# Gated cross-attention and quantised feed-forward: the constant row built from column sums, Gram products on GpSimd, and a new order of the work

**Profiler page.** The page is one execution under the profiler, slowest core; times in us unless marked ns, Lnnn a source line. Parts: engine busy times, 40 slices in busy tenths (PEclk is TensorE's granted clock), DMA queues, the critical chain, the costliest instruction groups (busy, mean ns, idle before and its releaser), DMA issues.

```text
span 361.8 us, 6566 instructions
## 1 busy us (share of the span) xinstructions
PE 349.2 (97%) x2360; PEld 237.2 (66%) x2360; DVE 323.6 (89%) x618; ACT 287.1 (79%) x493; POOL 148.9 (41%) x202
## 2 busy tenths in 40 slices
PE   8989989999999998999999999999999999999995
PEld 2656767887886885554434444444548888888884
DVE  3599999999999978999996967988779999999996
ACT  1376879889886975879789898989799999999520
POOL 2645578778789791069637246540000000000000
PEclk9899999999999999999999999999999999999999
DMA  7999998576312363767679992300292999995226
GB/s 225 371 407 403 395 322 280 200 221 224 119 18 101 119 218 130 321 261 311 285 296 364 339 402 97 111 5 3 101 391 84 361 419 423 427 423 220 89 117 234
DMA packets 25843, 88.97 MB, mean 246 GB/s; under 512 B 2449, under 2 KB 14225, under 8 KB 17362
## 3 DMA queue, kind: packets, MB, share of 16 engines
q1 hardware_dynamic: 25152, 88.09, 64.0%
q10 hardware_dynamic: 658, 0.46, 0.5%
HBM read 57.08 MB, written 31.46 MB: 245 GB/s over the span
## 4 chain that ended last, share of the span: by engine, by line
PE 63%; DVE 19%; ACT 8%; POOL 5%; issue 4%; DVEq 0%; ACTq 0%; POOLq 0%
PE PS L1565 20%; PE PS L1520 15%; PE PS L1395 6%; PE PS L1334 6%; DVE hmax L1112 6%; ACT ring L767 5%; PE PS L1518 4%; PE PS L1319 3%; DVE hmax L897 2%; PE PS L1376 2%; PE PS L1343 2%; DVE ring L1081 2%; PE PS L1355 2%; POOL ring L533 2%; POOL w1q L535 1%
## 5 line engine op out<-in xcount | busy, mean ns | idle before, releaser
L747 ACT ACTIVATE ring<-PS,bias,sc 128x512 f32<-128x512 f32 x128 | 98.9, 779 | 16.5 <-PE PS L1518 4.5
L1112 DVE TENSOR_REDUCE hmax<-ring 128x1 f32<-128x2048 f32 x30 | 66.5, 2271 | 2.7 <-ACT ring L747 2.7
L767 ACT ACTIVATE ring<-ring,sc 128x2048 int16<-128x2048 f32 x29 | 55.6, 1987 | 0.0
L1520 PE MATMUL PS<-mid,w1q 128*128 128x512 bf16 x256 | 55.4, 379 | 0.0
L1518 PE MATMUL PS<-mid,w1q 128*128 128x512 bf16 x244 | 53.7, 379 | 0.5 <-DVE mid L1099 0.5
L1520 PEld LDWEIGHTS PS<-mid,w1q 128*128 128x128 bf16 x256 | 25.0, 98 | 30.2
L1518 PEld LDWEIGHTS PS<-mid,w1q 128*128 128x128 bf16 x244 | 23.6, 98 | 28.8 <-ACT ring L747 0.9
L1565 PE MATMUL PS<-w2q,ring 128*128 128x256 f16 x336 | 39.0, 273 | 0.0
L1242 DVE SCALAR_TENSOR_TENSOR X<-PS,sc,X 128x512 f32<-128x512 f32 x48 | 35.6, 753 | 0.0
L1565 PEld LDWEIGHTS PS<-w2q,ring 128*128 128x128 f16 x336 | 32.9, 98 | 4.0
L1395 PEld LDWEIGHTS PS<-w2q,ring 128*128 128x128 f32 x256 | 29.2, 192 | 6.7 <-issue 6.7
(11 more groups left out here) (157 smaller groups left out, 634.6 us busy)
## 6 DMA issues: line engine op xcount, KB each, us to landing
spilled_hidden<-ring SPq DMA_DIRECT2D x20, 1024.0 KB, 4.5
ring<-spilled_hidden SPq DMA_DIRECT2D x20, 1024.0 KB, 8.7
ring<-in_ctxT SPq DMA_DIRECT2D x8, 1024.0 KB, 4.8
ring<-in_ctx SPq DMA_DIRECT2D x8, 896.0 KB, 9.1
X<-in_x SPq DMA_DIRECT2D x7, 1024.0 KB, 9.5
out<-X SPq DMA_DIRECT2D x7, 1024.0 KB, 9.3
ring<-in_w1T SPq DMA_DIRECT2D x4, 1024.0 KB, 13.1
ring<-in_w2T SPq DMA_DIRECT2D x8, 512.0 KB, 3.5
```

The source lines that it names most:

```text
L747: nc.scalar.activation(ring[:, s * CH + c, (h % CH) * N:(h % CH + 1) * N], PS[:, hidden_bank(s, h), :], ACT.Gelu, scale=SC1, bias=bias1[:, ...
L767: nc.scalar.activation(ring16[:, s * CH + c, 0:CW], ring[:, s * CH + c, :], ACT.Copy, scale=ISH).then_inc(hy_done, n)
L1112: V.tensor_reduce(hmax[:, bass.ds(CH * g + c, 1)], ring[:, s * CH + c, :], AX.X, ALU.max, apply_absolute_value=True).then_inc(hm_done, 1)
L1520: mm = nc.tensor.matmul(hidden.rearrange("p (i t w) -> p i t w", i=NT, t=NT), w, turned_block(g, k), start=(k == 0), stop=(k == NH - 1))
```

**Old kernel.**

- median of 3 runs: 363.52 us (363.42 to 363.9)
- span of the profiled execution: 361.8 us
- busy in the span: TensorE matmuls: 349.2 us (97%)
- VectorE: 323.6 us (89%)
- ScalarE: 287.1 us (79%)
- GpSimd: 148.9 us (41%)
- granted TensorE clock from 66.41 to 79.86 us: 1.00 of full speed

**Computes.**

```python
def _channel_attention(qm, km, vm, scale):          # 4 heads of 128 channels
    scores = jnp.einsum('bhdn,bhen->bhde', qh, kh) * scale
    attn = jax.nn.softmax(scores, axis=-1)
    out = jnp.einsum('bhde,bhen->bhdn', attn, vh)
    return out.transpose(0, 3, 1, 2).reshape(b, n, c)
...
att_global = _channel_attention(q * wqg + bqg, k * wkg + bkg, v * wvg + bvg, scale)
att_local = _channel_attention(q * wql + bql, k * wkl + bkl, v * wvl + bvl, scale)
return 2.0 * (att_global + att_local) * wp + bp
...
x = x + jnp.tanh(g_xattn[0]) * _L0_xattn_ref(_layernorm(x, axis=-1), ctx_1024, ctx_1024, ...)
x = x + jnp.tanh(g_ffn[0]) * _L0_ffn_ref(_layernorm(x, axis=-1), ...)   # quantise, w1, gelu, quantise, w2
```

**Patch.**

- The value biases come as two more spread rows, copied to SBUF once (`bvr`). Per head VectorE multiplies the scaled exponentials of both kinds with them, sums over both and over the columns and adds the output bias: one column of 128 sums (`ccol`). Four transposes of that column, broadcast over 128 columns, give the constant row in PSUM, and ScalarE copies it to SBUF. The copies of the turned blocks and the 16 matmuls with the value bias are gone.
- ScalarE copies the Gram matrix to SBUF, and GpSimd multiplies it with the weights; before, VectorE did it from PSUM.
- GpSimd scales the exponentials in two instructions over four blocks each, instead of eight.
- From the third image on, TensorE makes the sums of the keys ahead of the Gram matrix. ScalarE's squares of the image before move ahead of the Gram copy; GpSimd's key rows move ahead of the row statistics; VectorE's column products come after the new constants, and its largest square after the value weights. Two of its weight maxima move.

```diff
@@ -109,18 +110,18 @@
         L_sb = cut(P)
         first_row = cut(P)
         c_sb = cut(D)
-        row_vectors = sq_sb[0:1, 0:3, :].rearrange("p i d -> p (i d)")
+        row_vectors = sq_sb[0:1, :, :].rearrange("p i d -> p (i d)")
         ones = cut(P)
         w_stage = flat[:, 2 * CH * CW:]
         w2f = w2q[:, :].bitcast(F32)
-        Tn_sb = w2f[:, 0:1024].rearrange("p (j e) -> p j e", e=P)
+        G_sb = w2f[:, 0:512].rearrange("p (a h e) -> p a h e", a=2, h=2)
         W2o = w2f[:, 1024:2048].rearrange("p (j e) -> p j e", e=P)
         M_sb = [w2f[:, 2048 + 512 * m:2560 + 512 * m].rearrange("p (h e) -> p h e", h=NH) for m in range(2)]
-        bvb = w2f[:, 3072:4096].rearrange("p (j r) -> p j r", r=P)
+        bvr = w2f[:, 3072:4096].rearrange("p (g h e) -> p g h e", g=2, h=NH)
         Rh = mid[:, 0:512]
         rowc = mid[:, 512:1024]
         ksum = mid[:, 1024:1536].rearrange("p (h e) -> p h e", h=NH)
-        bpt = mid[:, 1536:2048]
+        weighed = mid[:, 1536:2048].bitcast(BF16).rearrange("p (h g e) -> p h g e", h=NH, g=2)
         S_sb = mid[:, 2048:3072].rearrange("p (j e) -> p j e", e=P)
         xqT = mid[:, :].bitcast(BF16).rearrange("p (s k n) -> p s k n", s=SLOTS, k=NH)
         xqB = mid[:, :].bitcast(BF16).rearrange("p (s t m) -> p s t m", s=SLOTS, t=NT)
...
@@ -505,14 +508,24 @@
                 pool.wait_ge(kc_done, b - 1)
                 nc.gpsimd.tensor_tensor(Rh[0:64, :], Rh[0:64, :], rowc[0:64, :], ALU.mult).then_inc(rh_done, 1)
+            def products(b):
+
+                pool.wait_ge(copied_g, b)
+                pool.wait_ge(exp_done, 8 * b)
+                for g in range(2):
+                    nc.gpsimd.tensor_tensor(S_sb[:, NH * g:NH * g + NH, :].rearrange("p (a h) e -> p a h e", a=2), G_sb,
+                                            W2o[:, NH * g:NH * g + NH, :].rearrange("p (a h) e -> p a h e", a=2),
+                                            ALU.mult).then_inc(gw_done, 1)
+
             def weighted(b):
                 pool.wait_ge(rz_done, b + 1)
                 nc.gpsimd.tensor_tensor(rw[:, :], rZ[:, :], wp2[:, :], ALU.mult).then_inc(rw_done, 1)
                 pool.wait_ge(rw_done, b + 1)
-                for j in range(2 * NH):
-                    nc.gpsimd.tensor_scalar(E_sb[:, j, :], E_sb[:, j, :], rw[:, j:j + 1], 1.0,
-                                            ALU.mult, ALU.mult).then_inc(en_done, 1)
+                for g in range(2):
+                    E = E_sb[:, NH * g:NH * g + NH, :]
+                    factors = rw[:, NH * g:NH * g + NH].rearrange("p (h e) -> p h e", e=1).to_broadcast([P, NH, P])
+                    nc.gpsimd.tensor_tensor(E, E, factors, ALU.mult).then_inc(en_done, NH)
             def rstd_out(b):
                 if b < B - 1:
...
@@ -536,8 +549,14 @@
             pool.wait_ge(consts, 9)
             for b in range(-2, B + 1):
+                if 1 <= b < B - 1:
+                    key_rows(b + 1)
+                if b == 0:
+                    products(1)
                 if b + 2 < B:
                     rstd_x(b + 2)
+                if 1 <= b < B - 1:
+                    products(b + 1)
                 if b == B - 2:
                     pool.wait_ge(g_done, B - 1)
                     pool.wait_ge(ks_step, 3 * (B - 1))
...
@@ -546,8 +565,6 @@
                     for i in range(NT):
                         nc.gpsimd.tensor_scalar(y_first[:, i].rearrange("p k d -> p (k d)"), X[:, 0, i, :],
                                                 nmean[:, i:i + 1], rstd[:, i:i + 1], ALU.add, ALU.mult).then_inc(yf_done, 1)
-                if 1 <= b < B - 1:
-                    key_rows(b + 1)
                 if b + 2 < B:
                     key_sum(b + 2)
                 if 1 <= b < B - 1:
...
@@ -635,13 +652,11 @@
                     nc.scalar.activation(out[:, i, :], X[:, b, i, :], ACT.Square, bias=nmean[:, t:t + 1],
                                          accum_out=ssq[:, t:t + 1]).then_inc(sq_done, 1)
-            def weights_out(b):
-
-                act.wait_ge(t_done, b + 1)
-                wait(act, c_done, b)
-                for g in range(2):
-                    nc.scalar.activation(Tn_sb[:, NH * g:NH * g + NH, :], psT[:, NH * g:NH * g + NH, :],
-                                         ACT.Copy).then_inc(tn_done, 1)
+            def constant_row(b):
+
+                act.wait_ge(c_done, b + 1)
+                wait(act, o_done, 4 * b)
+                nc.scalar.activation(c_sb, psC, ACT.Copy).then_inc(row_done, 1)
             def key_copy(b):
...
@@ -649,6 +664,12 @@
                 act.wait_ge(r_done, b)
                 nc.scalar.activation(Rh[0:64, :], psK, ACT.Identity, scale=1.0, bias=acol[0:64, 64:65]).then_inc(kc_done, 1)
+            def gram_copy(b):
+
+                act.wait_ge(a_done, b + 1)
+                wait(act, gw_done, 2 * b)
+                nc.scalar.activation(G_sb, psG, ACT.Copy).then_inc(copied_g, 1)
+
             def left_rows(b):
                 act.wait_ge(aT_done, b + 1)
...
@@ -673,6 +695,7 @@
             def exponentials(b):
                 wait(act, t_done, b)
+                wait(act, weighed_done, 4 * b)
                 wait(act, rz_done, b)
                 for j in range(2 * NH):
                     act.wait_ge(s_done, 8 * b + j + 1)
...
@@ -695,34 +718,29 @@
                 for h in range(NH):
                     nc.scalar.activation(W2o[:, NH * g + h, :], PS[:, 2 + g, h * P:(h + 1) * P], ACT.Copy,
                                          scale=WQ[g][:, h:h + 1]).then_inc(scaled, 1)
+            for g, bank in enumerate((4, 7)):
+                act.wait_ge(spread_done, 3 + g)
+                nc.scalar.activation(bvr[:, g].rearrange("p h e -> p (h e)"), PS[:, bank, :], ACT.Copy).then_inc(scaled, 1)
             left_rows(0)
             normalise(1)
             exponentials(0)
-            for g in range(2):
-                nc.scalar.activation(bvb[:, NH * g:NH * g + NH, :],
-                                     BV[g].rearrange("p (h r) -> p h r", r=1).to_broadcast([P, NH, P]),
-                                     ACT.Copy).then_inc(scaled, 1)
-            act.wait_ge(spread_done, 3)
-            nc.scalar.activation(bpt, psC, ACT.Copy, scale=tg[:, 0:1]).then_inc(scaled, 1)
             for b in range(B):
-                weights_out(b)
                 if 1 <= b < B - 1:
                     key_copy(b + 1)
+                if b >= 1:
+                    squares(b - 1, range(NT if b < B - 1 else NT - 1))
                 if b + 1 < B:
+                    gram_copy(b + 1)
                     left_rows(b + 1)
                 local_out(b)
+                constant_row(b)
                 if b + 2 < B:
                     normalise(b + 2)
                 if b + 1 < B:
                     exponentials(b + 1)
-                if b == B - 2:
-                    squares(b, range(NT - 1))
-                elif b == B - 1:
-                    squares(b - 1, range(NT - 1, NT))
-                    quantise_last_w1()
-                    squares(b, range(NT))
-                else:
-                    squares(b, range(NT))
+            squares(B - 2, range(NT - 1, NT))
+            quantise_last_w1()
+            squares(B - 1, range(NT))
             nc.scalar.preload_act_table(ACT.Gelu)
             act.wait_ge(t_done, B)
             act.wait_ge(xT_done, 1)
...
@@ -922,16 +940,18 @@
                 for j in range(NH * g, NH * g + NH):
                     V.tensor_scalar(E_sb[:, j, :], E_sb[:, j, :], rw[:, j:j + 1], None, ALU.mult).then_inc(en_done, 1)
-            def constant_row(b):
-
-                dve.wait_ge(scaled, 2 * NH + 3)
-                dve.wait_ge(c_done, b + 1)
-                wait(dve, o_done, 4 * b)
-                V.tensor_tensor(c_sb, psC, bpt, ALU.add).then_inc(row_done, 1)
+            def constants(b):
+
+                dve.wait_ge(scaled, 2 * NH + 2)
+                dve.wait_ge(en_done, 8 * b + 8)
+                wait(dve, c_done, b)
+                for h in range(NH):
+                    V.tensor_tensor_reduce(weighed[:, h], E_sb.rearrange("p (g h) e -> p g h e", g=2)[:, :, h], bvr[:, :, h],
+                                           1.0, bpc[:, h:h + 1], ALU.mult, ALU.add, ccol[:, h:h + 1]).then_inc(weighed_done, 1)
             def value_weights(b):
-                dve.wait_ge(tn_done, 2 * b + 1)
+                dve.wait_ge(t_done, b + 1)
                 for h in range(NH):
                     dve.wait_ge(tl_done, NH * b + h + 1)
                     V.scalar_tensor_tensor(M_sb[b % 2][:, h, :], psT[:, h, :], WV[0][:, h:h + 1], M_sb[b % 2][:, h, :],
...
@@ -964,16 +985,17 @@
                     statistics(b + 2)
                 if b == B - 2:
                     w1_max(range(10, 16))
+                if b >= 1:
+                    constants(b)
                 if b + 1 < B:
                     columns(b + 1)
-                    products(b + 1)
+                if b == -1:
```

(78 more changed lines are left out.)

**Effect.** The kernel now needs 4.2% more time.

The changed kernel takes 378.81 us (median of 4 runs, 377.7 to 379.86) against 363.65 us: slower, ratio 1.0415 with a 95% interval of 1.0393 to 1.0437, or 15 us. The profiled execution has a span of 376.4 us against 361.8. From its page: busy times, and the granted clock of TensorE in 40 slices.

A forecast was written before the change was run, and what follows sets the result against it. A new loop through statistics, constants, columns and ScalarE was to bound the middle turns at 13.6 us. Losses of 0.4 us over four turns and about 0.5 in the second image gave 363.5 + 0.9, rounded up to 364.6 us (361.9 to 368.2).

The forecast's parts named there:

- TensorE is no longer the limit in the middle: Middle turns: eight constant products (1.99 us) leave TensorE, four transposes (about 0.45) come; no engine is over 13.45 us.
- 11.9 was said: Middle turn: TensorE's predicted need, 11.9 us, against 13.45 us in the kernel before.
- A new loop through statistics, constants, columns and ScalarE sets the turn, 13.6 us: Middle turns: from reciprocals to the next reciprocals 3.6 + 1.4 + 0.3 + 1.1 + 7.2 = 13.6 us, 0.1 over the present turn.
- 3.6 said: Middle turn: from the start of the reciprocals to the end of the last statistics, 3.6 us.
- 1.4 said: Middle turn: VectorE's four constants, reductions over 256 elements standing ahead of the columns, 1.4 us together.
- 8.3 said: Middle turn: ScalarE in order, two copies (1.1 us), then left rows, local weights, normalising and exponentials (7.2 us).
- The loss is 0.4 us over four turns and 0.5 in the second image: Four turns of the new loop cost 0.4 us; the second image, with two weight maxima, about 0.5 us.
- the sum: Whole kernel: 363.5 + 0.9 us, rounded up to 364.6 because GpSimd has little slack.
- the two weight maxima: Second image: two weight maxima on VectorE come into the loop as well, about 0.5 us.
- The last image keeps its distance, and GpSimd's weight rounding after it stays as it is: End of the loop: last image's distance and GpSimd's weight rounding behind it unchanged, so no loss was added there.
- The way to a faster kernel (cheaper reductions, turns of 13.0 us): Middle turns: cheaper reductions or copies leave GpSimd's and VectorE's 12.5 us as floor, turns about 13.0, 361.8 us; faster 0.28.

The follow-up runs named there:

- idle matmuls and two other edits: Changed kernel with idle matmuls in TensorE's waits, GpSimd's first-weight quantisation cut to 32 of 1,024 columns, third-image row statistics ahead of second-image Gram products: 370.37 us, ratio 1.0192.

**Why the prediction was wrong.**

The largest single cause that the runs show is a lock between VectorE and GpSimd in the last image: 6.2 of the 15 us were lost behind the last softmax reciprocals, and about 5 of them are the lock's. Of the rest, 6.7 us were lost by the third image's reciprocals, where only a part has a shown cause, and 1.7 us in the turns between. Lock means here that an instruction of one engine lasts until one of the other has ended. After the last softmax reciprocals VectorE scales eight blocks of exponentials and forms four constants, and in the changed kernel GpSimd quantises the first weight matrix at the same time. The scalings took 3.27 us instead of 1.66 and three of the four constants 1.2 to 1.3 us each instead of 0.47; from those reciprocals to the row scale it was 25.6 us instead of 19.4. With GpSimd's quantisation cut to 32 of 1,024 columns in each of four pieces (the rest left out), and VectorE's program unchanged, the instructions went back to 1.66 and 0.47 to 0.51 us, the stretch to 19.2 us, and the kernel from 378.8 to 370.6 us; 1.8 us of that lie ahead of the stretch, and about 1.2 us may be the work left out (an estimate from the 2.26 us of one piece). In the kernel before, taking away the one wait that kept GpSimd's quantisation off the scalings stretched them to 4.09 us and the kernel from 363.8 to 367.6 us. There TensorE's granted clock was 1.00 beside the slow scalings. So it is the overlap that costs, in either program.

The Trainium skill states the rule on its page SBUF — State Buffer, section Who interferes with whom: "A DVE instruction with two SBUF inputs contends with a GpSimd instruction that reads SBUF", and the shared ports are an exclusive lock. The traces agree: constants, with both inputs in SBUF, ended 0.26 to 0.27 us behind GpSimd's instructions of 1.1 to 1.3 us, and scores that take one operand from PSUM kept their 0.28 us beside GpSimd. The same section of the Trainium skill's page SBUF — State Buffer counts `tensor_scalar`, the operation of the scalings, among those that can contend, where its operands meet the conditions of a 2-port mode. The traces agree here too: 1.66 us alone, 3.27 and 4.09 us beside GpSimd.

Point by point:

- **TensorE is no longer the limit in the middle.** Right: it is busy for 12.41 us of a turn, 13.45 before; 11.9 was said.
- **A new loop through statistics, constants, columns and ScalarE sets the turn, 13.6 us.** Right: the turn is 13.70 us. The terms: 3.35 us to the end of the statistics (3.6 said), 1.99 for the constants (1.4 said, without a row that gives it; undisturbed they stand 0.41 apart, 1.6 together, and the first took 0.84 beside GpSimd's key rows), 8.2 from the Gram copy to the next reciprocals (8.3 said). With the columns moved ahead of the constants, out of the way, three of four turns fell to 13.07 to 13.25 us.
- **The loss is 0.4 us over four turns and 0.5 in the second image.** Too small. The four turns from the third image to the seventh lost 1.0 us together. The turn from the second image's reciprocals to the third's grew by 2.0 us (14.0 to 16.0), by the profiles mostly through the clock, which the sum left out: TensorE waited there, its granted clock was 0.66 between 50 and 60 us, between its levels of 1.2 and 2.4 GHz, and 32 products took 5.61 us instead of 3.81. Idle matmuls in the waits brought them to 4.44 and the kernel to 376.6 us. With idle matmuls and two other edits the profile shows a clock of 1.00 through this turn, 3.84 us for the products and 14.5 us for the turn; the 0.5 us that are left agree in size with the forecast, though no run shows that they are the two weight maxima that it named.
- **The last image keeps its distance, and GpSimd's weight rounding after it stays as it is.** This step failed, and it held the largest part of the error, 6.9 of 14.2 us: the distance of the last two reciprocals grew by 0.7 us, and the stretch behind them by 6.2. The rounding moved: in the kernel before GpSimd had done two pieces by 120.6 us, just ahead of the last reciprocals at 120.7, and waited for the scaled exponentials before it went on. In the changed kernel it had the Gram products of the last image to make first (a wait of 2.84 us for ScalarE's copy, then 2.49 us from 121.2), began the rounding at 128.1, 1.1 us ahead of the reciprocals at 129.15, and so met the scalings; the next pieces met the constants, which are new at this place and which no wait protects. A wait that covers the scalings and the constants was not tried.
- **The start and the first turn were left out of the sum.** This step failed too. In the profiled execution the first reciprocals came 2.7 us late, and the turn from them to the second image's grew by another 2.0 us (16.05 to 18.03). With the two spread rows put back behind the first Gram matrices the kernel took 377.2 us; but two executions of other variants with the rows in front began as early as the kernel before. The rows and the clock are not told apart here: between 12 and 20 us the granted clock was 0.65 to 0.84 in five profiles with the rows in front and 0.96 to 1.00 in three without.
- **The way to a faster kernel (cheaper reductions, turns of 13.0 us)** did not come: the reductions were dearer than taken.

What stays open: the 6.7 us lost by the third image's reciprocals are only in part split between clock, start and lock. An early start alone left the second image's reciprocals 3.4 us late (42.26 us against 38.89, with the quantisation cut); with idle matmuls as well they were 1.6 us late (40.46). GpSimd's first two Gram products took 4.13 us beside four constants and 2.51 us clear of them, but putting other work ahead of them did not make the kernel faster. Idle matmuls and the cut quantisation together gave 370.4 us, no more than the cut alone; one reason is that idle matmuls sized for a long wait outlasted a short one by over 2 us.

**What to carry to other kernels.**

Before work is moved to GpSimd, list what VectorE reads from SBUF in the same microseconds, in the first and the last turn as well as in the middle: a wait that looks like slack may be what keeps the two apart. An engine that gets more work also does everything behind it later, and the new meeting place has to be looked for. When TensorE's matmuls are replaced by work elsewhere, look at its granted clock in the new waits: here it fell to 0.66 for 10 us, and a part of the gain was given back.

**What was not expected of the hardware.**

- The lock works in both directions. Four constants in a row (0.41 us apart) held two GpSimd products to 4.13 us instead of 2.5; and GpSimd's instructions of 1.1 to 1.3 us held constants of 0.47 us to 1.2 to 1.5 us.
- Even a product of eight columns on VectorE took 0.96 us beside GpSimd's quantisation, and 0.17 us alone.
- The same opening of TensorE's program reached its first reciprocals at 22.7 or at 25.8 us in the profiles of two variants, with a granted clock of 0.84 or 0.65 between 12 and 20 us.
